# VectorE's order in a graph layer: sums added ahead of the next one-hots, h and variance at the end of an iteration

## The chip, the cores and the metric

The kernel runs on one core of one Trainium2 chip. The metric is the device time of one execution in microseconds, from the first to the last of the work on the core. Times and traces are of the whole program, in float32 with a few small operands in bfloat16.

## The reference

The reference is one layer of a graph network with 6250 nodes of 128 features and 106250 edges of 3 types, then a residual and a layer norm:

```python
src = node_feature[edge_src]
parts = [relu(node_feature)]
for t in range(3):
    msg = relu(src @ W_e[t].T + b_e[t])
    msg = where((edge_type == t)[:, None], msg, 0)
    parts.append(segment_sum(msg, edge_dst, num_segments=N))
agg = concatenate(parts, axis=1)
for t in range(3):
    o = agg @ W_n[t].T + b_n[t]
    updated = where((node_type == t)[:, None], o, updated)
x = layernorm(x + (updated + node_feature))
```

So every edge brings a message of its source node, chosen by the edge's type; a node sums its messages by type; each node then takes one of three linear maps of its 512 sums and features, adds twice its own features, and is normalised over its 128 features.

## The kernel before

**Stages.** A first stage multiplies all nodes by the three edge matrices, applies the ReLU and stores the rows in a table in DRAM, 3 rows a node. Meanwhile VectorE sorts the edges: those with the same source and destination (self edges) are handled apart, and so are edges from a dense range of nodes and a remainder that is computed from x directly. Then the main loop runs 45 iterations, j = 0 to 44 (`NI`).

**An iteration.** It takes 14 chunks of 128 edges in four groups of 3, 4, 3 and 4 (`SLOTS`). For each chunk GpSimd issues one indirect gather of 128 table rows into the tile `msg` (a part of the tile `tab`, under whose name the trace lists it), L618. There is one buffer for each chunk of an iteration; GpSimd may gather into a group's buffers again once TensorE has summed the group (`group_summed`). TensorE multiplies each chunk with a one-hot matrix (`hot`, in the tile `work`), which places the edge's message at its destination and type in a window of 42 nodes: one sum of 126 columns a group, in one of two PSUM banks (`sum_group`, L1497). VectorE makes the one-hots of the next iteration (`one_hot`, L1099) and adds a finished sum into the accumulator `acc` in SBUF (`add_sums`, L1108). TensorE may write a bank again once VectorE has added the sum before the last (`added`).

**Beside the groups** an iteration has: 128 dense edges (VectorE's one-hots L1178; TensorE's `dense_turn` L1514; VectorE's `dense_mask` L1187; TensorE's `dense_make` L1527 and L1529; ScalarE's ReLU L746; TensorE's `dense_sum` L1536; VectorE's `dense_add` L1210), and, up to iteration 36, a part of the remainder (`early_...`, L1146 to L1153, L1467 to L1487). On TensorE the order is written by hand: sum 0, dense make, sum 1, dense sum, sum 2, the linear map of tile j-2, sum 3, dense turn of the next iteration.

**Finishing a tile of 128 nodes.** `finish_acc` (L1252) writes the sums of tile j-2 to `stage`; TensorE's `linear_open` and `linear_types` (L1567 to L1576) multiply it; `finish_h` adds twice the features and picks the node's type (h, L1221 and three times L1224), and takes mean and variance (L1227, L1229); ScalarE takes the square root (`finish_sd`, L781); `finish_y` (L1235, L1237) normalises, and SyncE stores. There is one buffer each for h, the variance and the root; TensorE's `linear_open` of a tile waits for the variance of the tile before (`fin_var`). In the kernel before, the linear map of tile j-2 runs in iteration j, and its h in iteration j+1 behind the add of sum 1; in the last iteration, `more=False`, the h of tile 41 stands at its head.

**Extra tiles.** Iterations 38 to 41 each also finish one of the last tiles of the graph (`extra`), with buffers of its own (z = 1). Its whole finish, h, root and output, stands on VectorE behind the iteration's groups. Behind iteration 2 VectorE also runs `judge` (small steps that decide whether the data fit the fast path), behind iteration 5 `decide`.

At the head of each iteration VectorE loads 4 or 5 registers with the windows' places (`load_bases`), and then runs `dense_mask`. Every engine works through its own queue in the order of the program.

Of the kernel before, what the change touches and what calls it, by code (L numbers as in the profile page):

```python
# [139 lines left out]
def build(nc, x, src, dst, etype, ntype, w_e, b_e, w_n, b_n, out):  # L140
# [5 lines left out]
    with ExitStack() as ctx:  # L146
# [500 lines left out]
        def _(act):  # L647
# [108 lines left out]
            def finish_x(nth, z=0, first=False):  # L756
                act.wait_ge(fin_xt[z], nth + 1)
                if not first:
                    act.wait_ge(fin_lin[z], nth)
                act.activation(stage[z][:, 0, :], ps[:, FIN_XT_PS[z], 0:P], ACT.Relu).then_inc(stage_xt[z], 1)  # L760
# [18 lines left out]
            def finish_sd(nth, z=0):  # L779
                act.wait_ge(fin_var[z], nth + 1)  # L780
                act.activation(sd[z][:, :], mv[z][:, 1:2], ACT.Sqrt, bias=eps[:, :]).then_inc(fin_sd[z], 1)  # L781

            def iteration(j, early=False, fin=True, extra=None, last=False):

                if last:
                    finish_sd(j - 3)
                    mask_selfs(ORDER[KE], 1)
                    finish_x(KE, 1)
                if extra is not None:
                    mask_selfs(ORDER[extra], 1)  # L790
                    finish_x(extra, 1, first=extra == 0)
                if j > 0:
                    dense_relu(j if j > 1 else 0)
                if early:
                    early_copy(j)
                if j > 2 and not last:
                    finish_sd(j - 3)
                if fin:
                    mask_selfs(j - 1)
                    finish_x(j - 1, first=isinstance(j, int) and j == 1)  # L800
                if j == 1:
                    dense_relu(1)
                if last:
                    finish_sd(j - 2)
                if extra is not None:
                    finish_sd(extra, 1)
                if last:
                    finish_sd(j - 1)
                    finish_sd(KE, 1)
# [24 lines left out]
        def _(dve):  # L834
# [260 lines left out]
            def one_hot(j, g):  # L1095

                first, n = FIRST_COLUMN[g], SLOTS[g]
                keys = key_t[:, j, first:first + n].rearrange("p (c o q) -> p c o q", o=1, q=1)
                dve.tensor_tensor(hot[:, first:first + n, :].rearrange("p c (t w) -> p c t w", w=WIN),  # L1099
                                  keys.broadcast_to((P, n, T, WIN)),  # L1100
                                  iota_win.rearrange("p (o t) w -> p o t w", o=1).broadcast_to((P, n, T, WIN)),
                                  ALU.is_equal).then_inc(hot_ready, 1)

            def add_sums(nth, base):

                cols = acc[:, :, bass.ds(base, WIN)]
                dve.wait_ge(added, nth)
                dve.tensor_tensor(cols, sums_bank(nth).rearrange("p (t c) -> p t c", t=T), cols, ALU.add  # L1108
                                  ).then_inc(added, 1)
# [107 lines left out]
            def finish_h(tile, nth, z=0, slot=None):  # L1217

                x_tile = xg[:, at(tile if slot is None else slot), :].rearrange("p a d -> p (a d)")
                dve.wait_ge(fin_xt[z], nth + 1)  # L1220
                fin_link(dve.tensor_tensor(h[z][:, :], x_tile, x_tile, ALU.add), nth, z, 1)  # L1221
                dve.wait_ge(fin_lin[z], nth + 1)  # L1222
                for t in range(T):
                    fin_link(dve.scalar_tensor_tensor(h[z][:, :], ps[:, LIN_PS[z], t * D:(t + 1) * D],  # L1224
                                                      mask[:, t, at(tile)], h[z][:, :], ALU.mult, ALU.add),
                             nth, z, t + 2)
                fin_link(dve.bn_stats(bnst[z][:, :], h[z][:, :]), nth, z, T + 2)  # L1227
                hold(dve)
                dve.bn_aggr(mv[z][:, :], bnst[z][:, :]).then_inc(fin_var[z], 1)  # L1229
# [26 lines left out]
            def iteration(j, extra=None, more=True):  # L1256
                bases_of = load_bases(j, 0 < j <= NE)
                if j == 1:
                    dense_mask(0)
                if j > 1:  # L1260
                    dense_mask(j)
                if not more:
                    finish_acc(j - 2, j - 2, 0, sums_ahead(j), j)
                    finish_h(j - 3, j - 3)
                for g in range(NG):
                    dve.wait_ge(group_summed, NG * j + g + 1)
                    if more:
                        one_hot(j + 1, g)
                    if g == 1 and j > 1:
                        dve.wait_ge(stage_acc[0], j - 1)  # L1270
                    if g == FIN + 1 and not more:
                        dve.wait_ge(stage_acc[0], j)
                    if g == FIN and extra is not None:
                        dve.wait_ge(stage_acc[1], extra + 1)
                    if g == (FIN if j == 1 else FIN + 1) and j > 0:
                        dve.wait_ge(d_added, 2 * (j + 1 if j > 1 else j))
                    if g == 0 and j == 2:
                        dve.wait_ge(d_added, 2 * j)
                    add_sums(sums_ahead(j, g), bases_of[g])
                    if g == 0:  # L1280
                        if j > 1 and more:
                            finish_acc(j - 2, j - 2, 0, sums_ahead(j), j)
                        if j > 1:
                            dense_hot(j)
                        if j == 1:
                            dense_hot(0)
                        if 0 < j <= NE:
                            early_select(j - 1)
                        if j > 2 and not more:
                            finish_y(j - 3, j - 3)  # L1290
                    if g == 1:
                        if j > 2 and more:
                            finish_h(j - 3, j - 3)
                        if 0 < j <= NE:
                            early_add(j - 1, bases_of[NG])
                        if j < NE:
                            early_hot(j)
                        if j == 1:
                            first_of = load_bases(0, False)
                            dense_add(0, sums_ahead(j, FIN), (first_of[0], first_of[2]))  # L1300
                            dense_onehot(1)
                        if not more:
                            dve.wait_ge(fin_y[0], j - 2)
                            finish_h(j - 2, j - 2)
                        if extra is not None:
                            finish_acc(ORDER[extra], extra, 1, sums_ahead(j, g) + 1, j)
                    if g == FIN:
                        if j > 1:
                            dense_add(j, sums_ahead(j, g) + 1, (bases_of[0], bases_of[2]))
                        if j == 1:  # L1310
                            dense_mask(1)
                            dense_hot(1)
                            self_masks()
                        if j > 2 and more:
                            finish_y(j - 3, j - 3)
                        if j > 1 and more:
                            dense_onehot(j + 1)
                        if not more:
                            finish_y(j - 2, j - 2)
                            finish_acc(j - 1, j - 1, 0, sums_ahead(j, g) + 1, NI)  # L1320
                    if g == FIN + 1:
                        if j == 1:
                            dense_add(1, sums_ahead(j, g) + 1, (bases_of[0], bases_of[2]))
                        if j < 2:
                            dense_onehot(j + 1 if j else 0)
                if not more:
                    finish_acc(ORDER[KE], KE, 1, ALL_SUMS, NI)
                if extra is not None:
                    finish(ORDER[extra], extra, 1)
                if not more:  # L1330
                    dve.wait_ge(fin_y[0], j - 1)
                    finish_h(j - 1, j - 1)
                    finish_h(ORDER[KE], KE, 1)
                    finish_y(j - 1, j - 1)
                    finish_y(ORDER[KE], KE, 1)
# [378 lines left out]
```

## Time and profile before

| what | value |
|---|---|
| median of 3 runs | 922.81 us (921.47 to 926.05) |
| the profiled execution, its own time | 921.16 us |
| its span | 919.4 us |
| mean granted clock of TensorE | 0.932 |
| instructions | 13056 |

The span runs from the first to the last instruction in the profile; the time of the execution is a little longer. In the rows below, PE is TensorE's matmuls, DVE VectorE, ACT ScalarE, POOL GpSimd. A row of the timeline gives start and duration in us, engine, line, operation, output and inputs, and in brackets the idle time of the engine just ahead and what released it. "x8" merges eight records of the same kind that follow each other, and the duration is then that of all. A granted clock of 1.00 is 2.4 GHz, of 0.50 1.2 GHz; a number between is a mean over the stretch.

### The profile page before, as it was taken

What the parts mean: (1) busy time and instruction counts of PE and PEld (TensorE: products, weight loads), DVE (VectorE), ACT (ScalarE), POOL (GpSimd) and SP (SyncE); (2) the same over time, 40 slices, a digit from 0 to 9 for tenths busy, and PEclk for the clock granted to TensorE, in tenths of its full rate; (3) what the DMA queues carried; (4) which work ended last, traced back from release to release, by engine and by line L of the source; (5) the groups of instructions that cost most, each with busy time, mean ns of one, the idle gap of its engine ahead of it and who ended that gap; (6) DMA issues with size and microseconds to landing.
All of it is one profiled execution on the core that took longest, in us unless ns stands there. A gap on an engine that the chain in (4) does not pass through costs nothing. (4 is left out here: it accounts for less than half of the span.)

```text
span 919.4 us, 13056 instructions
## 1 busy us (share of the span) xinstructions
PE 715.4 (78%) x4200; PEld 564.5 (61%) x4200; DVE 678.8 (74%) x1498; ACT 150.4 (16%) x397; POOL 681.1 (74%) x718
## 2 busy tenths in 40 slices
PE   5692048898888788789788788888878878888876
PEld 3361036777776666677666666666666666666754
DVE  6999985688877777768776786777777666567563
ACT  3393000021111010111111111111111011111111
POOL 7887777577777777777777777777777777777771
PEclk9796577999999999989999999999999999999899
DMA  8586233344334324334334333334334344333320
GB/s 252 157 309 186 57 83 84 81 70 113 84 79 112 84 79 111 84 80 111 84 81 110 84 81 110 86 79 110 87 79 124 87 119 112 79 83 110 78 67 26
DMA packets 65777, 94.03 MB, mean 102 GB/s; under 512 B 16497, under 2 KB 49233, under 8 KB 65711
## 3 DMA queue, kind: packets, MB, share of 16 engines
q0 software_dynamic: 22432, 45.99, 20.5%
q1 hardware_dynamic: 40577, 43.14, 15.8%
q10 hardware_dynamic: 2702, 4.08, 1.4%
q8 instruction: 34, 0.56, 0.2%
q14 instruction: 32, 0.26, 0.1%
HBM read 80.23 MB, written 12.92 MB: 101 GB/s over the span
## 5 line engine op out<-in xcount | busy, mean ns | idle before, releaser
L618 POOL DMA_INDIRECT tab<-message_table,idx_t x630 | 596.3, 947 | 198.4 <-issue 195.9
L1497 PE MATMUL ps<-work,tab 128*128 128x126 f32 x1260 | 185.9, 290 | 117.0 <-DMA tab<-message_table,idx_t 114.0
L1497 PEld LDWEIGHTS ps<-work,tab 128*128 128x128 f32 x1260 | 165.2, 200 | 146.8 <-issue 138.0
L1099 DVE TENSOR_TENSOR work<-key_t,ps 128x378 f32<-128x378 f32 (+1 forms) x180 | 109.7, 611 | 110.9 <-PE ps L1497 106.5
L1576 PE MATMUL ps<-wn_t,stage 128*128 128x384 f32 x294 | 104.3, 492 | 2.2 <-DVE stage L1252 2.2
L1527 PE MATMUL ps<-we_t,order_f 128*128 128x128 f32 x540 | 89.5, 306 | 18.1 <-DVE order_f L1187 17.9
L1187 DVE TENSOR_TENSOR order_f<-ps,dst_raw 128x768 f32<-128x768 f32 x45 | 43.1, 958 | 71.0 <-PE ps L1514 66.6
L614 POOL DMA_INDIRECT xg<-in_x,esrc_t x67 | 78.7, 1175 | 20.4 <-issue 18.0
L1527 PEld LDWEIGHTS ps<-we_t,order_f 128*128 128x128 f32 x540 | 73.7, 207 | 25.6 <-DVE order_f L1187 22.3
L1576 PEld LDWEIGHTS ps<-wn_t,stage 128*128 128x128 f32 x294 | 55.8, 192 | 41.3 <-issue 3.4
L1108 DVE TENSOR_TENSOR acc<-ps,acc 128x126 f32 x216 | 61.2, 283 | 11.9 <-PE ps L1497 11.0
L746 ACT ACTIVATE dense_f<-ps 128x256 f32<-128x256 f32 x45 | 17.3, 384 | 315.2 <-PE ps L1529 315.2
L1514 PE MATMUL ps<-first_wide,tab 128*128 128x128 f32 x450 | 60.0, 282 | 3.4 <-DVE first_wide L1178 3.4
L1514 PE MATMUL ps<-dense_f,tab 128*128 128x128 f32 x450 | 58.5, 278 | 0.0
L1514 PEld LDWEIGHTS ps<-first_wide,tab 128*128 128x128 f32 x450 | 55.8, 198 | 4.2 <-DVE acc L1210 2.3
L1477 PE MATMUL ps<-we_t,xst 128*128 128x384 f32 x142 | 56.1, 520 | 0.0
L1224 DVE SCALAR_TENSOR_TENSOR h<-ps,mask,h 128x128 f32<-128x128 f32 x147 | 51.6, 351 | 5.5 <-PE ps L1576 0.2
L1514 PEld LDWEIGHTS ps<-dense_f,tab 128*128 128x128 f32 x450 | 55.0, 195 | 0.0
L781 ACT ACTIVATE sd<-mv,eps 128x1 f32<-128x1 f32 x49 | 14.4, 295 | 228.1 <-DVE mv L1229 228.1
L1429 PE MATMUL ps<-we_t,work 128*128 128x384 f32 x98 | 43.6, 529 | 3.3 <-DVEq L856 3.3
L776 ACT ACTIVATE wn_raw<-wn_raw,smask 128x128 f32<-128x128 f32 x132 | 42.7, 386 | 8.8 <-DVE smask L1039 8.8
L1210 DVE TENSOR_TENSOR acc<-ps,acc 128x216 f32 x90 | 34.5, 383 | 12.3 <-PE ps L1536 6.7
(228 smaller groups left out, 938.9 us busy)
## 6 DMA issues: line engine op xcount, KB each, us to landing
tab<-message_table,idx_t POOLq DMA_INDIRECT x630, 2.6
message_table<-tab SPq DMA_DIRECT2D x24, 384.0 KB, 3.7
dst_raw<-dense_types SPq DMA_DIRECT2D x45, 192.0 KB
wn_raw<-message_table SPq DMA_DIRECT2D x22, 384.0 KB, 3.5
src_wide<-dense_lists SPq DMA_DIRECT2D x45, 128.0 KB
xg<-in_x SPq DMA_DIRECT2D x11, 256.0 KB, 3.8
work<-in_x ACTq DMA_DIRECT2D x10, 256.0 KB
out<-xg SPq DMA_DIRECT2D x10, 256.0 KB
```

Source lines behind the costliest of these rows:

```text
L614: pool.indirect_dma_start(xg[:, q, :], None, x, bass.IndirectOffsetOnAxis(ap=rows, axis=0)).then_inc(x_gathered, 16)
L618: pool.indirect_dma_start(msg[:, slot, :], None, table, bass.IndirectOffsetOnAxis(ap=rows, axis=0)).then_inc(signal, 16)
L1099: dve.tensor_tensor(hot[:, first:first + n, :].rearrange("p c (t w) -> p c t w", w=WIN), keys.broadcast_to((P, n, T, WIN)), iota_win.rearr ...
L1108: dve.tensor_tensor(cols, sums_bank(nth).rearrange("p (t c) -> p t c", t=T), cols, ALU.add).then_inc(added, 1)
L1187: dve.tensor_tensor(dxm, dxt_ps.rearrange("p i (o e) -> p i o e", o=1).broadcast_to((P, 2, T, P)), dtypes[:, j % 2, :].rearrange("p (i t e ...
L1224: fin_link(dve.scalar_tensor_tensor(h[z][:, :], ps[:, LIN_PS[z], t * D:(t + 1) * D], mask[:, t, at(tile)], h[z][:, :], ALU.mult, ALU.add), ...
L1429: pe.matmul(ps[:, MSG_PS + i, 0:T * D], xt[:, par, i, :], we_t[:, :], start=True, stop=False)
L1477: ins = pe.matmul(ps[:, E_MSG_PS[c], 0:T * D], xst[:, c, :], we_t[:, :], start=True, stop=True)
L1497: ins = pe.matmul(sums_bank(nth), msg[:, column, :], hot[:, column, :], start=(c == 0), stop=(c == n - 1))
L1514: ins = pe.matmul(dxt_ps[:, :, s * DENSE:(s + 1) * DENSE], dx[:, (SETS - 1 - s) * DT + k, :], donehot[s][:, k, :, :], start=(k == 0), stop ...
L1527: pe.matmul(dmsg_ps[:, side, :], dxm[:, side, t, :], we_t[:, t * D:(t + 1) * D], start=(t == 0), stop=False)
L1576: ins = pe.matmul(lin, stage[z][:, i, :], wn_t[:, i, :], start=False, stop=(i == T))
```

## The change

VectorE's queue and one place on ScalarE's are reordered; no operation, buffer, transfer or signal is added or taken away but one wait on VectorE for its own earlier step. In each group the add of the sum comes ahead of the one-hots of the next iteration, and not behind. The h and variance of tile j-2 are made at the end of iteration j, behind group 3's add and one-hots and ahead of `judge`, `decide` or an extra tile's finish; before, they were made in iteration j+1. In the last iteration the step for tile 41 falls away, since iteration 43 has done it. ScalarE's square root of tile j-3 goes ahead of the other work of iteration j.

```diff
 ScalarE, iteration(j)
+                if j > 2 and not last:
+                    finish_sd(j - 3)
                 if extra is not None:
                     mask_selfs(ORDER[extra], 1)
                     finish_x(extra, 1, first=extra == 0)
...
                 if early:
                     early_copy(j)
-                if j > 2 and not last:
-                    finish_sd(j - 3)
 VectorE, iteration(j)
                 if not more:
                     finish_acc(j - 2, j - 2, 0, sums_ahead(j), j)
-                    finish_h(j - 3, j - 3)
                 for g in range(NG):
                     dve.wait_ge(group_summed, NG * j + g + 1)
-                    if more:
-                        one_hot(j + 1, g)
...
                     add_sums(sums_ahead(j, g), bases_of[g])
+                    if more:
+                        one_hot(j + 1, g)
...
                     if g == 1:
-                        if j > 2 and more:
-                            finish_h(j - 3, j - 3)
                         if 0 < j <= NE:
                             early_add(j - 1, bases_of[NG])
...
                         if j < 2:
                             dense_onehot(j + 1 if j else 0)
+                        if j > 1 and more:
+                            dve.wait_ge(fin_y[0], j - 2)
+                            finish_h(j - 2, j - 2)
```

## Rows read from the trace of the kernel before

**Rows 1.** The page: busy time of the engines, and GpSimd's gathers among the groups

```profile
PE 715.4 (78%) x4200; PEld 564.5 (61%) x4200; DVE 678.8 (74%) x1498; ACT 150.4 (16%) x397; POOL 681.1 (74%) x718
...
L618 POOL DMA_INDIRECT tab<-message_table,idx_t x630 | 596.3, 947 | 198.4 <-issue 195.9
```

**Rows 2.** Timeline of GpSimd: the two gathers that start late

```profile
166.47 0.95 POOL L618 DMA_INDIRECT tab<-message_table,idx_t  x1 [6.58 <-issue]
...
187.81 0.95 POOL L618 DMA_INDIRECT tab<-message_table,idx_t  x1 [0.38 <-PE ps L1497]
```

**Rows 3.** Timeline behind the judgement: the mask of iteration 3 and TensorE's wait

```profile
181.62 0.96 DVE L1187 TENSOR_TENSOR order_f<-ps,dst_raw 128x768 f32<-128x768 f32 x1 [1.15 <-issue]
...
182.63 0.94 PE L1527 MATMUL ps<-we_t,order_f 128*128 128x128 f32 x6 [2.19 <-DVE order_f L1187]
```

**Rows 4.** Timeline of iteration 4: mask, start and end of the h block, sum 3

```profile
197.08 0.96 DVE L1187 TENSOR_TENSOR order_f<-ps,dst_raw 128x768 f32<-128x768 f32 x1 [1.68 <-PE ps L1514]
...
203.31 0.28 DVE L1221 TENSOR_TENSOR h<-xg 128x128 f32<-128x128 f32 x1
...
205.38 0.29 DVE L1108 TENSOR_TENSOR acc<-ps,acc 128x126 f32 x1
...
208.74 1.05 PE L1497 MATMUL ps<-work,tab 128*128 128x126 f32 x8
```

**Rows 5.** Timeline of iterations 38 to 42: sums, dense matmuls, the extra tile's end, masks

```profile
799.13 1.05 PE L1497 MATMUL ps<-work,tab 128*128 128x126 f32 x8
...
805.74 0.94 PE L1527 MATMUL ps<-we_t,order_f 128*128 128x128 f32 x6 [1.63 <-DVE order_f L1187]
...
816.82 1.05 PE L1497 MATMUL ps<-work,tab 128*128 128x126 f32 x8
...
840.89 0.94 PE L1527 MATMUL ps<-we_t,order_f 128*128 128x128 f32 x6 [2.33 <-DVE order_f L1187]
...
852.67 1.05 PE L1497 MATMUL ps<-work,tab 128*128 128x126 f32 x8
...
856.12 0.83 PE L1497 MATMUL ps<-work,tab 128*128 128x126 f32 x6
856.43 0.18 DVE L1229 BATCH_NORM_AGGREGATE mv<-bnst 128x2 f32<-128x6 f32 x1
...
857.17 0.34 DVE L1237 TENSOR_SCALAR xg<-h,mv,rstd 128x128 f32<-128x128 f32 x1
858.26 0.96 DVE L1187 TENSOR_TENSOR order_f<-ps,dst_raw 128x768 f32<-128x768 f32 x1 [0.74 <-issue]
...
859.27 1.14 PE L1527 MATMUL ps<-we_t,order_f 128*128 128x128 f32 x6 [2.32 <-DVE order_f L1187]
```

**Rows 6.** Timeline of TensorE in iteration 43: dense matmuls and sum 3

```profile
874.98 0.94 PE L1527 MATMUL ps<-we_t,order_f 128*128 128x128 f32 x6 [0.38 <-DVE order_f L1187]
...
886.19 1.13 PE L1497 MATMUL ps<-work,tab 128*128 128x126 f32 x8 [1.32 <-DMA tab<-message_table,idx_t]
```

**Rows 7.** Waits of TensorE from 874 to 888 us: total, times, longest

```profile
PE ps L1497 <- DMA tab<-message_table,idx_t: 3.5, 3, 1.8
```

**Rows 8.** Timeline: a long wait in iteration 36, and the head of the last iteration

```profile
753.22 0.90 PE L1497 MATMUL ps<-work,tab 128*128 128x126 f32 x6 [3.58 <-DMA tab<-message_table,idx_t]
...
889.92 0.96 DVE L1187 TENSOR_TENSOR order_f<-ps,dst_raw 128x768 f32<-128x768 f32 x1 [1.68 <-PE ps L1514]
...
893.46 0.32 PE L1567 MATMUL ps<-bn_parts,pick_parts 128*128 128x384 bf16 x1 [2.64 <-DVE mv L1229]
```

**Rows 9.** Stretches: length, TensorE's busy time (records), granted clock, DMA share, GB/s

```profile
182.00:188.00 6.00, 5.37 (x29) 0.72 0.65 47
...
753.00:761.00 8.00, 7.78 (x35) 0.57 0.25 70
860.00:867.00 7.00, 6.99 (x28) 0.52 0.52 133
894.00:898.00 4.00, 3.63 (x8) 0.57 0.28 77
```

## The prediction

> **What bounds the kernel now.** I read the page's groups first, then GpSimd's timeline, then TensorE's and VectorE's timeline where GpSimd was late and at the end. Iteration j is a pass of the main loop; its four sums on TensorE are sum 0 to sum 3. The engines' busy shares lie close together (TensorE 78%, VectorE and GpSimd 74% each) and say little. GpSimd's group says more: 630 gathers of 947 ns, with 198.4 us idle ahead of them, nearly all released by "issue" and by no engine [rows 1]. Without the one stop of 6.3 us below, that is (596.3 + 198.4 - 6.3) / 630 = 1.251 us a gather, or 17.52 us for the 14 of an iteration. In the timeline the reader is to see two late gathers among many that stand 1.25 us apart: the queue stood still once, 6.58 us ahead of 166.47, and waited once for a sum by a hair, 0.38 us ahead of 187.81 where 0.30 is usual [rows 2]. After that no wait on TensorE in GpSimd's timeline reaches 0.38 us. So the middle of the kernel runs at GpSimd's pace, and a longer or shorter way on VectorE is seen in the time only where TensorE is late with a sum whose gather buffer GpSimd wants back, or behind the last gather.
>
> **The adds ahead of the one-hots.** The same two instructions change places 4 times an iteration; the add ends some 0.5 us earlier. In the middle TensorE then waits for gathers all the same, and ahead of 166.47 the late chain goes through other work of VectorE, ScalarE and TensorE. I take 0, with 0 to -0.5 us in the range; the pair as a whole takes as long as before, so what follows it is not later.
>
> **h and variance at the end of an iteration.** The block takes 2.07 us of VectorE, from its first add at 203.31 to the next instruction at 205.38 [rows 4]. It leaves the stretch between sums 1 and 2, where TensorE has other matmuls, and goes behind the add of sum 3. Queued behind it on VectorE there: the judgement in iteration 2, the decision in iteration 5, the finish of an extra tile in iterations 38 to 41, and always the register loads and the dense mask of the next iteration (L1187). TensorE's dense matmuls (L1527) wait for that mask, and all sums but sum 0 stand behind them. ScalarE's square root goes to the head of its iteration and finds its input there: 0. SyncE's stores and loads wait for the same signals as before: 0.
>
> *Start.* In iteration 3 the mask starts 1.15 us after the judgement, and TensorE has waited 2.19 us for it [rows 3]; sum 1 behind it is the one that GpSimd met by a hair at 187.81 [rows 2]. There is no cover: +2.07 us, paid by every later gather.
>
> *Middle.* From mask to the end of sum 3 an iteration that waits for no gather takes 12.71 us (197.08 to 208.74 + 1.05) [rows 4]. Then come add, one-hot, block and register loads. The kernel before shows this sequence in an extra iteration: 4.54 us from the end of sum 3 (852.67 + 1.05) to the mask at 858.26. Of these, 0.74 us (856.43 to 857.17) are the way to the extra tile's output, which a plain iteration lacks [rows 5]: 3.8 us, and I take 0.2 for a fifth register. 12.71 + 4.0 = 16.7 us is under 17.52, so TensorE still catches up, by 0.8 us an iteration. Price 0; what it costs if that cover is gone is the last rival.
>
> *Extra tiles, iterations 38 to 41.* Here the block comes on top of the extra tile's own. Before: sum 3 to mask 4.54, mask to dense matmuls 1.01 (858.26 to 859.27), dense matmuls to the end of sum 3 12.13 (805.74 to 816.82 + 1.05) [rows 5]. That is 17.68 us, already over GpSimd's 17.52. Inside the 12.13 us TensorE's matmuls stand nearly back to back, so taking the block out of there gives nothing. After: 6.61 + 1.01 + 12.13 = 19.75 us. So TensorE and VectorE set the pace from the end of sum 3 of iteration 38 on (799.13 + 1.05 = 800.18 [rows 5]), and I sum the rest as one chain:
> - to the mask of iteration 39, 6.61; to the mask of 42, three times 19.75 = 59.25.
> - two plain iterations: 1.01 + 8.84 + 3.80 = 13.65 each, 27.30 together. The 8.84 is 874.98 to 886.19 + 1.13 [rows 6], less the 3.5 us of waits for gathers in it [rows 7].
> - the last part: 29.48 us before, from the mask at 889.92 to the end at 919.40. There the block of tile 41 stood ahead of everything; TensorE waited 2.64 us for its variance [rows 8] and ran on at 1.2 GHz, which lost some 1.56 us [rows 9]. Both go: 25.28 us.
>
> Sum 118.4 us, against 119.2 before (919.40 - 800.18): -0.8 us. At a full clock the last part pays for the extra tiles.
>
> *The clock.* In iterations 39 to 42 TensorE waits longer for the mask. Before, sum 0 ends at 856.12 + 0.83 = 856.95 and the dense matmuls start 2.32 us later [rows 5]; after, 2.07 more, about 4.4 us, four times in a row. Behind idle times of 2.19, 2.32, 3.58 and 2.64 us [rows 3, 5, 8] the granted clock fell to the 1.2 GHz level; the means over these stretches are 0.72, 0.52, 0.57 and 0.57. Busy time times the missing share of the clock gives what each lost: 1.50, 3.36, 3.35 and 1.56 us, mean 2.44 [rows 9]. One idle time, 2.33 us ahead of 840.89 [rows 5], left the clock at 2.4 GHz. Four falls: +9.8 us, from 0 (none) to 13.4 (four of the longest).
>
> The Trainium skill, "TensorE: Matmul & The Clock Gate", section "HAM oscillation — how this bites in real kernels", tells of a loop whose wait brings the low clock back in every pass, so that it is paid each time and not once. By that rule the sum keeps the four falls; paid once, the change would come to +3.7 us. The rows agree so far as a fall came back behind each of the longer waits.
>
> **The sum.** +2.07 - 0.8 + 9.8 = +11.1 us. The profiled execution took 921.16 us (span 919.40, 1.76 around it), 1.65 under the median of three; on it the sum gives 932.3, on the median 933.9. I say 933.
>
> **The rivals.**
> 1. *Forecast, 0.63:* 927 to 942. The low end has two falls. The high end has four of the longest and some 4 us from falls in iterations 4 to 10, where GpSimd starts without slack and TensorE waits some 1.8 us for each mask (4.0 + 1.01, less the 3.23 from the end of sum 3 at 853.72 to that of sum 0 at 856.95 [rows 5]).
> 2. *GpSimd's queue carries the time, 0.22:* the longer waits bring the clock down once or never, and the rest cancels: +2.07 - 0.8 and 0 to 2.4, or 922.4 on the profiled execution to 926.5 on the median. For it: the wait of 2.33 us with a full clock. Against it: all waits that were longer.
> 3. *Faster, 0.07:* the last part decides. If TensorE holds 17.5 us in the extra iterations after all, and the judgement's delay is met by an equal gain at the start (where GpSimd stood for 6.58 us [rows 2]), what is left is the 2.64 + 1.56 us behind the last gathers: -4.2, or 917 to 918.6. It decides from the point at which VectorE finds 2.2 us of the 19.75 idle, which these rows don't show; against it stand the 17.68 us before with a block less.
> 4. *The loop turns slower than the queue, 0.08:* 0.8 us more than my 16.7 and a plain iteration passes 17.52; then each of some 33 costs. At 18.0 us that is 0.5 x 33 = 16 on top of the forecast: 945 to 955.
>
> The Trainium skill, "Perfetto Trace Analysis", section "Identifying the Most-Contended Engine", looks for the engine with the highest occupancy and improves that one first. The change alters the order of VectorE's work and no engine's occupancy, so by this rule the time stays at 922.8; its chance is within the second rival's. The waits ahead of 187.81 and of 893.46 [rows 2, 8], which hang on the order alone, speak against it.
>
> **How the numbers follow.** 933 is the forecast's own sum. The range, 921 to 942, takes in the forecast and the second rival and leaves out the third and the fourth, 15 in 100. A measurement of this kernel can tell about 0.5% from no change, 4.6 us. Slower than 927.4 are the forecast, nearly whole, and the fourth: 0.68. Within are the second and the rims of the first and third: 0.25. Faster than 918.2 is the third alone: 0.07.
>
> **What would show it.** In the trace of the changed kernel: (a) the gather at 187.81 some 2 us later, with about 2.4 us of wait ahead of it; (b) masks in the middle still 17.5 us apart; (c) in iterations 39 to 42 masks 20 to 23 us apart, TensorE idle some 4.4 us ahead of L1527, and a granted clock of 0.5 behind it; (d) GpSimd waiting for sums of iterations 41 and 42; (e) no wait of TensorE for the variance at the head of the last iteration. The forecast is wrong if (c) shows a full clock or masks 18 us apart, and far off if (b) fails.

## The result, and the profile after

The changed kernel takes 931.79 us in the median (925.63 to 934.03), the kernel before beside it 921.65: a ratio of 1.0106 with a 95% interval of 1.0083 to 1.0130, or +9.8 us (7.6 to 12.0). The profiled execution took 932.42 us, its span is 930.6 us and the mean granted clock 0.911 (before 0.932). 933 was forecast, as slower.

Three lines of the page, and VectorE's mask among the groups by line (busy time, mean ns, then the idle time just ahead and what ended it), of the changed kernel:

```profile
PE 724.1 (78%) x4200; PEld 579.7 (62%) x4200; DVE 673.9 (72%) x1498; ACT 149.4 (16%) x397; POOL 678.7 (73%) x718
...
PEclk9796577999899999899998999998999999977799
...
L618 POOL DMA_INDIRECT tab<-message_table,idx_t x630 | 594.6, 944 | 213.7 <-issue 196.3 <-PE ps L1497 17.4
...
L1187 DVE TENSOR_TENSOR order_f<-ps,dst_raw 128x768 f32<-128x768 f32 x45 | 43.1, 958 | 45.6 <-issue 40.3 <-PE ps L1514 5.2
```

The same group of the kernel before:

```profile
L1187 DVE TENSOR_TENSOR order_f<-ps,dst_raw 128x768 f32<-128x768 f32 x45 | 43.1, 958 | 71.0 <-PE ps L1514 66.6 <-issue 4.3
```

The busy shares have hardly moved against [rows 1]; what is new is 17.4 us in which GpSimd waits for TensorE's sums (some 2.5 before), and three slices of clock 7 at the end. The mask's group shows where the block went in a plain iteration: VectorE used to wait there for TensorE's dense turn (66.6 us in all), now 5.2. The block fills that wait, and what sticks out of it makes the mask later.

GpSimd's timeline: all gathers behind its stop that waited over 0.6 us, and the last gather.

```profile
169.45 0.95 POOL L618 DMA_INDIRECT tab<-message_table,idx_t  x1 [9.45 <-issue]
...
192.82 0.94 POOL L618 DMA_INDIRECT tab<-message_table,idx_t  x1 [2.44 <-PE ps L1497]
...
861.18 0.94 POOL L618 DMA_INDIRECT tab<-message_table,idx_t  x1 [4.33 <-PE ps L1497]
...
870.72 0.94 POOL L618 DMA_INDIRECT tab<-message_table,idx_t  x1 [1.11 <-PE ps L1497]
...
883.98 0.94 POOL L618 DMA_INDIRECT tab<-message_table,idx_t  x1 [4.84 <-PE ps L1497]
...
913.94 0.94 POOL L618 DMA_INDIRECT tab<-message_table,idx_t  x1 [0.31 <-issue]
```

These rows take the time apart better than the chain of waits does, since every gather is in them. From the end of the stop (the first of these rows, [rows 2] before) to the start of the last gather the kernel before needs 901.00 - 166.47 = 734.5 us (its last gather starts at 901.00), the changed one 913.94 - 169.45 = 744.5; behind the last gather 18.4 and 16.7. So +10.0 for the gathers, -1.7 behind them; a single gather took 944 ns here and 947 before, and what this does to the +10.0 stands under the table below. The other 3.0 us of the profiled difference of 11.2 lie ahead of 166.47 and 169.45. Of them 1.9 stand already in VectorE's setup, ahead of the first changed instruction, and in a second profile of the changed kernel the stop ends at 165.46: chance, not the change.

The mask of iteration 3 and TensorE's wait for it, against [rows 3]; then two masks of the middle:

```profile
186.68 0.96 DVE L1187 TENSOR_TENSOR order_f<-ps,dst_raw 128x768 f32<-128x768 f32 x1 [1.15 <-issue]
...
187.69 1.65 PE L1527 MATMUL ps<-we_t,order_f 128*128 128x128 f32 x6 [4.26 <-DVE order_f L1187]
...
289.47 0.96 DVE L1187 TENSOR_TENSOR order_f<-ps,dst_raw 128x768 f32<-128x768 f32 x1 [1.14 <-issue]
...
306.31 0.96 DVE L1187 TENSOR_TENSOR order_f<-ps,dst_raw 128x768 f32<-128x768 f32 x1 [1.14 <-issue]
```

TensorE waits 4.26 us where it waited 2.19: 2.07 more, as long as the block; and six dense matmuls that took 0.94 us take 1.65, the 1.2 GHz level. In the middle an iteration takes 16.84 us while TensorE catches up, and GpSimd waits for nothing.

Iterations 38 to 44, against [rows 5, 6, 8]: the end of the lead, the masks, and TensorE's dense matmuls behind four of them. The last two rows are the head of the last iteration.

```profile
802.87 1.05 PE L1497 MATMUL ps<-work,tab 128*128 128x126 f32 x8
...
810.50 0.96 DVE L1187 TENSOR_TENSOR order_f<-ps,dst_raw 128x768 f32<-128x768 f32 x1 [0.74 <-issue]
811.51 0.99 PE L1527 MATMUL ps<-we_t,order_f 128*128 128x128 f32 x6 [4.05 <-DVE order_f L1187]
812.65 1.65 PE L1527 MATMUL ps<-we_t,order_f 128*128 128x128 f32 x6
...
832.10 0.96 DVE L1187 TENSOR_TENSOR order_f<-ps,dst_raw 128x768 f32<-128x768 f32 x1
833.11 1.65 PE L1527 MATMUL ps<-we_t,order_f 128*128 128x128 f32 x6 [3.76 <-DVE order_f L1187]
...
854.12 0.96 DVE L1187 TENSOR_TENSOR order_f<-ps,dst_raw 128x768 f32<-128x768 f32 x1 [0.74 <-issue]
855.14 1.65 PE L1527 MATMUL ps<-we_t,order_f 128*128 128x128 f32 x6 [4.42 <-DVE order_f L1187]
...
877.03 0.96 DVE L1187 TENSOR_TENSOR order_f<-ps,dst_raw 128x768 f32<-128x768 f32 x1 [0.74 <-issue]
878.04 1.65 PE L1527 MATMUL ps<-we_t,order_f 128*128 128x128 f32 x6 [4.37 <-DVE order_f L1187]
...
892.94 0.96 DVE L1187 TENSOR_TENSOR order_f<-ps,dst_raw 128x768 f32<-128x768 f32 x1 [0.93 <-issue]
...
905.43 0.32 PE L1567 MATMUL ps<-bn_parts,pick_parts 128*128 128x384 bf16 x1
905.59 0.96 DVE L1187 TENSOR_TENSOR order_f<-ps,dst_raw 128x768 f32<-128x768 f32 x1 [0.31 <-issue]
```

The masks stand 21.60, 22.02 and 22.91 us apart. Six dense matmuls that took 0.94 us before [rows 5] take 1.65 behind waits of 3.76 to 4.42, at 811.51 from the second half on: the low level in four iterations running. In the last iteration L1567 no longer waits for the variance.

### The profile page after: what moved, and what is told of

It is laid out like the page before. It is cut to its first block and busy times, and to the rows that moved or that the text cites. A ratio compares the mean times of both kernels' runs of the same rounds, so it can differ in the third digit from the quotient of the medians.

```text
span 930.6 us, 13184 instructions
## 1 busy us (share of the span) xinstructions
PE 724.1 (78%) x4200; PEld 579.7 (62%) x4200; DVE 673.9 (72%) x1498; ACT 149.4 (16%) x397; POOL 678.7 (73%) x718
## 5 line engine op out<-in xcount | busy, mean ns | idle before, releaser
L1497 PE MATMUL ps<-work,tab 128*128 128x126 f32 x1260 | 188.7, 294 | 60.8 <-DMA tab<-message_table,idx_t 31.1
L1497 PEld LDWEIGHTS ps<-work,tab 128*128 128x128 f32 x1260 | 173.2, 208 | 78.8 <-issue 46.3
L1527 PE MATMUL ps<-we_t,order_f 128*128 128x128 f32 x540 | 99.7, 330 | 73.0 <-DVE order_f L1187 73.0
L1527 PEld LDWEIGHTS ps<-we_t,order_f 128*128 128x128 f32 x540 | 80.8, 224 | 83.8 <-DVE order_f L1187 80.2
L760 ACT ACTIVATE stage<-ps 128x128 f32<-128x128 f32 x49 | 13.6, 277 | 305.5 <-PE ps L1558 305.5
L1487 PE MATMUL ps<-ehot,esel 128*128 128x126 f32 x142 | 26.5, 312 | 27.9 <-DVE esel L1153 27.9
```

Source lines behind the costliest of these rows:

```text
L1497: ins = pe.matmul(sums_bank(nth), msg[:, column, :], hot[:, column, :], start=(c == 0), stop=(c == n - 1))
L1527: pe.matmul(dmsg_ps[:, side, :], dxm[:, side, t, :], we_t[:, t * D:(t + 1) * D], start=(t == 0), stop=False)
```

## The experiments

All times are against the kernel before on the same chip, in the same series. In the profile of each I take the four numbers of GpSimd's timeline as above:

| kernel | time to before, us (95%) | stop ends | last gather | between | behind it to the end |
|---|---|---|---|---|---|
| before | | 166.47 | 901.00 | 734.5 | 18.4 |
| changed | +9.8 (7.6 to 12.0) | 169.45 | 913.94 | 744.5 | 16.7 |
| changed, again | +8.7 (7.2 to 10.4) | 165.46 | 909.33 | 743.9 | 16.9 |
| adds_only | +1.4 (-0.5 to 3.1) | 166.82 | 901.56 | 734.7 | 22.4 |
| h_only | +7.0 (4.2 to 9.7) | 167.41 | 911.91 | 744.5 | 16.2 |
| extra_old | +0.7 (-0.8 to 2.2) | 167.34 | 905.28 | 737.9 | 20.1 |
| mask_first | +115 (113 to 118) | | | | |
| clock_fill | -0.4 (-1.5 to 0.7) | 166.95 | 903.07 | 736.1 | 14.6 |
| no_start | +8.4 (6.7 to 10.0) | 167.38 | 907.96 | 740.6 | 16.6 |
| tail_only | -4.0 (-5.5 to -2.5) | 165.89 | 898.92 | 733.0 | 15.3 |
| start_block | +6.2 (3.8 to 8.5) | 166.66 | 904.86 | 738.2 | 19.3 |
| after_late | +0.8 (-0.5 to 2.2) | 165.71 | 902.14 | 736.4 | 15.1 |
| tail_late | -2.7 (-4.2 to -1.1) | 166.03 | 899.01 | 733.0 | 14.5 |
| tail_fill | -3.4 (-5.1 to -1.7) | 165.63 | 898.83 | 733.2 | 14.6 |

(A ratio of 1.0095, for example, times the 920.23 us of before in that series is +8.7.)

One difference in the column "between" is not the change's. By the pages a gather takes 946 to 947 ns in before, adds_only, h_only and extra_old, and 944 to 945 in all others; what sets this is not shown. Call the gather at 187.81 in [rows 2] the one that closes the start; 570 more follow it. Where none of these waited over 0.8 us, they took 713.2 to 713.4 us in before, adds_only and extra_old, and 711.6 to 712.0 in clock_fill, start_block, after_late, tail_only, tail_late and tail_fill. So a kernel of the second kind looks some 1.4 us better beside before than it is: at equal gathers the +10.0 of the changed kernel is some +11.4, and tail_only's 733.0 is no gain.

And each profile is one execution. Those of adds_only (925.82 us) and extra_old (927.21) are the slowest of their kernel's runs, that of h_only (929.86) the second slowest of six, and that of no_start (926.37) the fastest of six.

**The two parts apart.** adds_only is before with the first part:

```diff
                     dve.wait_ge(group_summed, NG * j + g + 1)
-                    if more:
-                        one_hot(j + 1, g)
...
                     add_sums(sums_ahead(j, g), bases_of[g])
+                    if more:
+                        one_hot(j + 1, g)
```

> The kernel before with one part of the change: in each group the add of the sum stands ahead of the next one-hots; h and variance stay where they were. My theory: no difference, 0 with -0.5 to +0.5 us against the kernel before (some 921.6), since in the middle TensorE waits for gathers all the same and the pair of instructions takes as long as before. Rival, that this order makes the cost of the change: +6 to +10 us.

921.48 us to 920.09, ratio 1.0015 (0.9995 to 1.0034): 0 is within the interval, the median lies beyond the +0.5 that was expected. h_only is the changed kernel with this edit undone.

> The kernel before with the other part of the change: h and variance at the end of the iteration (and ScalarE's root at the head of the next); the one-hots stay ahead of the adds. My theory: the whole cost is here, +9 to +11 us against the kernel before, as in the changed kernel (931.8). In the extra iterations the add of sum 3 stands behind the one-hots, 0.5 us later, which changes nothing of the time to the next mask. Rival, that the order of adds and one-hots makes the cost: 0 to +3.

926.32 us, ratio 1.0076 (1.0046 to 1.0105): the median is below the +9 to +11 that was expected, which the interval reaches. The cost is with h and variance. That its 744.5 us between stop and last gather equal the changed kernel's is chance: its gathers are slower, and its waits of over 0.6 us for sums shorter (11.4 us in all, 12.7 in the changed kernel). Whether the adds' order brings the 1.4 us to the changed kernel's cost, the intervals leave open. In the profile of adds_only the gathers took 0.2 us more than before; its other 4.0 us lie behind the last gather, and the last section comes back to them.

**Where along the kernel.** extra_old takes the changed kernel's move back in iterations 38 to 41 alone (the root on ScalarE likewise):

```diff
+                        if EXTRA_AT < j <= EXTRA_AT + KE:
+                            finish_h(j - 3, j - 3)
...
-                        if j > 1 and more:
+                        if j > 1 and more and not EXTRA_AT <= j < EXTRA_AT + KE:
                             dve.wait_ge(fin_y[0], j - 2)
                             finish_h(j - 2, j - 2)
```

> The changed kernel, but the h and variance of the tiles of iterations 38 to 41 (those that also finish an extra tile) are made where the kernel before makes them, behind the add of sum 1 one iteration later. My theory, that the price of the change lies in these four iterations: what stays is the judgement's delay, +2.07, and the gain behind the last gathers, -4.2, so -2.1 against the kernel before, some 919.5 (918 to 922), and masks of iterations 39 to 42 some 17.5 to 18 apart. Rival, that the block at the end of the iteration costs in the plain iterations too, or that the start costs what the change costs: +5 or more, over 926.

920.10 us to 920.09, ratio 1.0008 (0.9991 to 1.0024). So these four iterations hold nearly the whole price: 8 to 9 us go with them, 38 other blocks stay. The other expectation, masks 17.5 to 18 us apart, failed in the profiled execution, the slowest of 13: the masks of iterations 39 to 42 stand 19.8, 20.3 and 20.3 us apart, at a granted clock of 0.54 to 0.60 behind waits of 1.81 to 2.43 us, as in adds_only (last section). That 0.7 and not -2.1 came out is explained in part: the start cost 3.2 us in this profile and not 2.07 (24.50 us from the stop to the gather that closes it, before 21.34), which makes -1.0 of the -2.1. The rest is open.

no_start leaves out the block behind iteration 2 (h of tile 0 is made where it was before), and clock_fill gives TensorE matmuls to do while it waits; the changed kernel ran again beside them.

```diff
 no_start
-                        if j > 1 and more:
+                        if j > 2 and more:
 clock_fill, TensorE, ahead of dense_make(j)
+                        if isinstance(j, int) and EXTRA_AT < j <= EXTRA_AT + KE:
+                            ahead = sums_ahead(j, 1)
+                            pe.wait_ge(added, ahead - len(AGG) + 1)
+                            for _ in range(20):
+                                pe.matmul(sums_bank(ahead), ident[:, :], ident[:, 0:T * WIN], start=True, stop=True)
```

> The changed kernel once more, beside the next three on the same chip. As measured before, +10 us against the kernel before (+8 to +12).

928.47 us to 920.23, ratio 1.0095 (1.0078 to 1.0113).

> The changed kernel, but iteration 2 makes no h: that of tile 0 is made in iteration 3 behind the add of sum 1, as in the kernel before, so the judgement and the mask of iteration 3 come 2.07 us earlier. My theory, that every later gather pays this delay: -2.1 us against the changed kernel (-1 to -3.5). Rival, that the start has slack and the whole cost arises from iteration 38 on: 0.

928.40 us, ratio 1.0091 (1.0073 to 1.0109): by the medians 0.1 us, not 2.1. In its profile the gather that closes the start does come back, 21.45 us behind the end of the stop (before 21.34, changed 23.37 and 24.50):

```profile
167.38 0.95 POOL L618 DMA_INDIRECT tab<-message_table,idx_t  x1 [8.56 <-issue]
...
188.83 0.94 POOL L618 DMA_INDIRECT tab<-message_table,idx_t  x1 [0.53 <-PE ps L1501]
```

and the last gather is 3.3 to 3.9 us earlier, counted from the stop. The medians and the profile, which is of the fastest of the six executions, don't agree here, so the price of the start was asked the other way round, in start_block below.

> The changed kernel; in iterations 39 to 42 TensorE multiplies 20 times 128x126 in float32, into a bank that sum 1 overwrites afterwards, ahead of its wait for the mask. At 0.157 us each (0.94 us for six, as ahead) that fills 3.1 of the 4 us that TensorE waits there; the results are not used. My theory, that each of the four waits costs some 2.4 us of lower clock: the clock stays at 2.4 GHz, extra iterations take 19.75 us and not 22.2, and the time falls by 9 us against the changed kernel (6 to 10), to +0 to +2 against the kernel before. Rival, that the low clock behind these waits hides beside VectorE's work and the longer way of VectorE alone makes the cost: 0 against the changed kernel, or up to +4 if the added matmuls run at the low clock.

919.88 us, ratio 0.9996 (0.9984 to 1.0008): 8.6 us under the changed kernel of the same series, by added work alone. The mean granted clock of iterations 39 to 42 behind the mask (third number from the end), first changed, then clock_fill:

```profile
811.00:822.00 11.00, 10.48 (x45) 8.42 (x46) 4.83 (x12) 1.42 (x5) 8.38 (x9) 0.69 0.22 54
833.00:843.00 10.00, 9.89 (x44) 8.33 (x45) 4.09 (x11) 1.42 (x5) 7.56 (x9) 0.67 0.20 52
855.00:866.00 11.00, 10.86 (x44) 8.84 (x45) 4.16 (x11) 1.42 (x5) 5.32 (x6) 0.62 0.30 86
878.00:889.00 11.00, 10.96 (x52) 9.13 (x53) 5.79 (x14) 1.53 (x5) 4.74 (x6) 0.73 0.30 85
```

```profile
809.00:820.00 11.00, 11.00 (x67) 8.58 (x67) 7.32 (x16) 1.69 (x6) 8.26 (x10) 1.00 0.27 74
828.00:838.00 10.00, 10.00 (x64) 7.98 (x63) 6.47 (x16) 1.61 (x6) 7.56 (x8) 1.00 0.21 54
847.00:857.00 10.00, 10.00 (x62) 7.91 (x61) 6.73 (x16) 1.52 (x6) 7.56 (x9) 1.00 0.37 108
866.00:877.00 11.00, 11.00 (x77) 9.38 (x76) 7.93 (x19) 1.53 (x5) 8.26 (x10) 1.00 0.39 109
```

The fill itself was mis-sized. Each of the 20 matmuls is two records in the trace:

```profile
805.80 4.63 PE L1626 MATMUL ps<-ident 128*128 128x126 f32 x40
...
809.04 0.96 DVE L1187 TENSOR_TENSOR order_f<-ps,dst_raw 128x768 f32<-128x768 f32 x1 [0.74 <-issue]
```

4.63 us instead of 3.1, so it ends 0.43 us behind the mask here (810.43 to 810.00), and 0.76, 0.15 and 0.11 us behind it in the other three iterations. Even so the masks stand 18.6, 19.5 and 19.1 us apart. No gather waits there any more.

**The gain alone, and two ways to more.** tail_only is before with one move, the h of tile 41:

```diff
                 if not more:
                     finish_acc(j - 2, j - 2, 0, sums_ahead(j), j)
-                    finish_h(j - 3, j - 3)
...
                             dense_onehot(j + 1 if j else 0)
+                        if j == NI - 2:
+                            dve.wait_ge(fin_y[0], j - 2)
+                            finish_h(j - 2, j - 2)
```

> The kernel before with one move alone: h and variance of tile 41 are made at the end of iteration 43 and no longer at the head of the last. My theory, that this is the gain in the change: TensorE's wait of 2.64 us for the variance and the low clock behind it (1.56 us) go, -4.2 us against the kernel before (-2.5 to -5). Rival, that the last part is carried by VectorE's or ScalarE's work and not by this wait: 0 (-0.5 to +1).

915.90 us to 920.23, ratio 0.9956 (0.9940 to 0.9973). In its last iteration the linear map starts 0.18 us behind the variance's end and ahead of the mask:

```profile
888.83 0.18 DVE L1229 BATCH_NORM_AGGREGATE mv<-bnst 128x2 f32<-128x6 f32 x1
889.19 0.33 PE L1569 MATMUL ps<-bn_parts,pick_parts 128*128 128x384 bf16 x1
889.32 0.96 DVE L1187 TENSOR_TENSOR order_f<-ps,dst_raw 128x768 f32<-128x768 f32 x1 [0.31 <-issue]
```

This version beats both kernels. tail_late adds a move of the extra tile's finish into the next iteration; tail_fill adds 12 of clock_fill's matmuls.

```diff
 tail_late: tail_only, and (root and linear_open move along)
-                if extra is not None:
-                    finish(ORDER[extra], extra, 1)
...
                     if g == 1:
+                        if EXTRA_AT < j <= EXTRA_AT + KE:
+                            finish_h(ORDER[j - 1 - EXTRA_AT], j - 1 - EXTRA_AT, 1)
...
                     if g == FIN:
+                        if EXTRA_AT < j <= EXTRA_AT + KE:
+                            finish_y(ORDER[j - 1 - EXTRA_AT], j - 1 - EXTRA_AT, 1)
 tail_fill: tail_only, and clock_fill's lines with range(12)
```

> The kernel of tail_only, and besides h, root and output of an extra tile are made one iteration later, behind the adds of sums 1 and 2, so that nothing of the extra tile stands between sum 3 and the next mask in iterations 38 to 41. My theory, that the way from sum 3 to the mask is what costs there: TensorE's waits for the mask in iterations 39 to 42 fall from 2.1 to 2.4 us to under 1, the clock stays at 2.4 GHz, masks 17.5 us apart, and what tail_only loses to the low clock in these iterations (its masks stand 20.4, 19.9 and 19.2 us apart) goes as far as the gathers don't hold: -2 to -4 us against tail_only, -6 to -8 against the kernel before. Rival, that the same work costs as much behind sums 1 and 2, since TensorE's next step waits for it there too: 0 or more against tail_only.

> The kernel of tail_only, with 12 added matmuls of 128x126 (1.9 us at 0.157 each) ahead of TensorE's wait for the mask in iterations 39 to 42, as in clock_fill; results not used. My theory, that waits of 2.1 to 2.4 us bring the low clock in some executions of the kernel before as well: the time falls by 2 to 4 us against tail_only. Rival, that in the kernel without the block these falls cost nothing, since gathers hold TensorE up behind them: 0.

916.61 and 915.73 us to 918.79, ratios 0.9971 (0.9954 to 0.9988) and 0.9963 (0.9945 to 0.9982). The theory fell on the size: neither is better than tail_only. The table says why. tail_only's gathers already run from the stop to the last one in 733.0 us without a long wait for a sum; 733.0 and 733.2 is what the other two need. Behind the last gather 0.7 to 0.8 us are left, within the intervals. TensorE's waits for the mask did fall to 0.38 us in tail_late, so they were there to be removed, and cost almost nothing in that kernel. What the gathers hold up anyway is free.

after_late is the changed kernel with tail_late's move.

> The changed kernel with the same move of the extra tiles' finish. Now the way from sum 3 to the mask in iterations 38 to 41 holds the block of h and variance alone, as in the plain iterations. My theory, that the change costs only where the block stands on top of the extra tile's finish: masks of iterations 39 to 42 some 17 to 18 us apart, -8 to -10 us against the changed kernel, so -2 to +2 against the kernel before (what stays is the start, the gain of the last part and the adds). Rival, that the block at this place costs in these iterations by itself: +4 or more against the kernel before.

919.52 us, ratio 1.0009 (0.9995 to 1.0024), as expected: with the block alone behind sum 3, and not on top of an extra tile's finish, iterations 38 to 41 cost nothing that these runs show. Beside tail_late it takes 2.9 us more (medians 919.52 and 916.61); in the profiles, between stop and last gather, 736.4 to 733.0. That is the start: 24.50 us from the stop to the gather that closes it, 21.22 in tail_late. The 570 gathers behind it take 711.9 and 711.8 us.

**The start, and the order behind sum 3.** start_block puts 13 adds of unused result ahead of the judgement of the kernel before:

```diff
                 if j == BAD_AT - 1:
+                    for _ in range(13):
+                        link(dve.tensor_tensor(h[1][:, :], ident[:, :], ident[:, :], ALU.add))
                     judge()
```

> The kernel before, with 13 adds of 128x128 (some 4.0 us, twice the block of the change) on VectorE behind iteration 2, ahead of the judgement; their result is not used. My theory, that the start has no slack and every later gather pays: +4 us against the kernel before (+3 to +6, the upper end with a fall of the clock). Rival, that what is lost at the start is won back before the end: 0 to +1.

925.83 us, ratio 1.0067 (1.0041 to 1.0092), just above the +3 to +6 that were expected. Two rows of its timeline, the mask of iteration 3 and the gather that closes the start:

```profile
186.13 0.96 DVE L1187 TENSOR_TENSOR order_f<-ps,dst_raw 128x768 f32<-128x768 f32 x1 [1.15 <-issue]
...
193.03 0.94 POOL L618 DMA_INDIRECT tab<-message_table,idx_t  x1 [5.31 <-PE ps L1499]
```

From the stop (166.66) to this gather 26.37 us, before 21.34: 5.0 more. The gathers behind it take 711.8 us, as in tail_only, so nothing of this is won back; the table shows only +3.7 because the gathers of before are the slower ones. The start has no slack. That no_start's time doesn't show it stays open; after_late and extra_old, which keep the start's delay, come out 4.8 and 4.7 us above tail_only, against the 3.2 us that the start takes in their profiles.

mask_first keeps every instruction of the changed kernel and takes the next mask ahead of the block.

```diff
                         if j > 1 and more:
+                            dense_mask(j + 1)
                             dve.wait_ge(fin_y[0], j - 2)
                             finish_h(j - 2, j - 2)
```

> The changed kernel, but the dense mask of iteration j+1 is taken ahead of h and variance of tile j-2 (and so ahead of the judgement, the decision and an extra tile's finish too). VectorE's work is the same. My theory, that the block costs only because the mask is queued behind it: the mask comes some 2 us behind the end of sum 3, an extra iteration takes some 15 us from mask to mask where no gather is waited for, GpSimd's queue carries the time to its end, and the gain of the last part is left, -4.2 against the kernel before, some 917.4 (916 to 920); no wait over 2.3 us of TensorE for a mask. Rival, that the block costs wherever it stands at the end of an iteration, since the adds behind it come later too: 921 or more.

1035.03 us to 920.09, ratio 1.1254: the rival held, and by far more than it said. One iteration, on VectorE and TensorE:

```profile
326.47 1.05 PE L1498 MATMUL ps<-work,tab 128*128 128x126 f32 x8
...
330.13 0.96 DVE L1187 TENSOR_TENSOR order_f<-ps,dst_raw 128x768 f32<-128x768 f32 x1 [1.59 <-PE ps L1515]
...
331.00 0.28 DVE L1221 TENSOR_TENSOR h<-xg 128x128 f32<-128x128 f32 x1
...
334.64 0.29 DVE L1108 TENSOR_TENSOR acc<-ps,acc 128x126 f32 x1 [1.58 <-issue]
...
335.30 0.55 DVE L1252 TENSOR_TENSOR stage<-acc,ps 128x384 f32<-128x384 f32 x1
...
335.99 0.41 PE L1468 MATMUL ps<-ident,xg 128*128 128x128 f32 x2 [2.74 <-DVE stage L1252]
336.26 2.00 PE L1498 MATMUL ps<-work,tab 128*128 128x126 f32 x8
```

VectorE now waits 1.59 us for the dense turn with nothing to do, then mask, block and 1.58 us of register loads stand one behind the other ahead of the add of sum 0 and of `finish_acc` (L1252). TensorE has a further step behind that, the transposes of L1468, and sum 1 is behind them. It runs at the low level (2.00 us for what took 1.05). Masks stand 20.7 us apart from iteration 5 to 20, against GpSimd's 17.5: 3.2 us in each of the 36 iterations that have this step would be the 115 us; what the last iterations lose or win back besides was not taken apart.

## Why the prediction was right, point by point

- **The adds first, 0.** Not settled: +1.4 us (-0.5 to 3.1).
- **Start, +2.07.** The mechanism held: the mask 2.07 us later behind iteration 2, GpSimd waiting 2.44 us there. The size was a lower end. From the stop to that gather it is +2.0 us in one profile of the changed kernel (23.37 to 21.34) and +3.2 in the other (24.50). Counted from the stop, the mask is 2.1 us late in both; what differs is how long the low clock lasts behind it. The six dense matmuls run at the low level in both (1.65 us), and the kernel before fell there as well (the second six 1.35 us, mean clock 0.72 [rows 9]). But sum 1 runs at the full clock in the first profile and at the low one in the second:

```profile
191.50 1.05 PE L1497 MATMUL ps<-work,tab 128*128 128x126 f32 x8
```

```profile
187.77 1.91 PE L1497 MATMUL ps<-work,tab 128*128 128x126 f32 x8
```

In its sum the prediction priced the clock from iteration 39 on only; it had no term for a longer fall here.

- **Middle, 0.** Held: 16.8 us where 16.7 was worked out. From iteration 20 to 37 masks stand 17.5 us apart on average, before 17.6. after_late holds the block in every iteration and needs, from the gather that closes the start to the last one, no more than before (902.14 - 190.21 = 711.9 us; tail_late, whose gathers are as long, 711.8, before 713.2). mask_first shows the fourth rival: where the block can't fill VectorE's wait for the dense turn, the loop turns slower than the queue.
- **Extra tiles.** Forecast 19.75 us of way and 2.44 of clock, 22.2 in all; measured 21.60, 22.02 and 22.91, in the second profile 21.00, 21.34 and 22.23. From mask 42 to 43 forecast 16.1, measured 15.91 and 15.94. The way was a little too long: with the clock held up it is 18.6 to 19.5 us, 19.1 on average, though the fill overruns the mask. So a fall costs some 3.1 us in one profile (22.2 - 19.1) and 2.4 in the other (21.5 - 19.1), where 2.44 was forecast.
- **From the end of sum 3 of iteration 38 to the end.** Forecast 128.2 us, measured 930.6 - 803.92 = 126.7. The term that was most off is the plain iteration before the last: 13.65, measured 12.65 (892.94 to 905.59).
- **The last part, -4.2.** Held: tail_only alone gives -4.0 (-5.5 to -2.5).
- **The clock, +9.8.** The mechanism held: without the falls the time is 8.6 us less. The Trainium skill, "TensorE: Matmul & The Clock Gate", section "HAM oscillation — how this bites in real kernels", tells of a wait in a loop that brings the low clock back in every pass; the windows of the changed kernel agree, with 0.62 to 0.73 in each of four iterations.
- **The sum.** +11.1 for +9.8. Part of the agreement of the profiled 932.42 with the forecast's 932.3 is luck: 3.0 us of it lie ahead of the stop. From the stop on, the change costs 8.2 us in one profile (761.2 to 752.9) and 7.8 in the other, some 1.4 us more of each at equal gathers.

Of the rivals, the one that the queue carries the time describes clock_fill: take the low clock away, and the time is that of before. The Trainium skill, "Perfetto Trace Analysis", section "Identifying the Most-Contended Engine", takes the engine with the highest occupancy as the one to improve first. Read as a forecast, as the prediction did, that would have left the time at 922.8: busy shares moved by 2 points at most, the time by 9.8 us. Of the signs, (a), (c), (d) and (e) are in the rows above, and (b) in the averages; the clock of (c) is a mean of 0.62 to 0.73 over 10 to 11 us, so the low level did not last through them.

## What to carry to other kernels

Price an added step on an engine's queue by the first thing that stands behind it, and by the idle time that it fills: the same 2 us cost nothing behind sum 3 in plain iterations, 8 to 9 us for four of them on top of an extra tile's finish, and 115 us one place further back. Where one queue paces the kernel, count from its first to its last instruction and what comes behind that; waits elsewhere, and the low clock that follows them, cost only as far as they stop this queue or lie behind its end. And split a change of mixed effect: here moving the step for one tile alone kept the gain without the cost.

## What was not expected of the hardware

**Waits of a little over 2 us lowered the clock in some cases and not in others.** In adds_only, whose way from sum 3 to the mask is as long as before, TensorE's waits and the windows behind them in iterations 39, 41 and 42 are:

```profile
806.06 1.65 PE L1527 MATMUL ps<-we_t,order_f 128*128 128x128 f32 x6 [2.15 <-DVE order_f L1187]
...
846.08 1.09 PE L1527 MATMUL ps<-we_t,order_f 128*128 128x128 f32 x6 [2.42 <-DVE order_f L1187]
866.33 0.94 PE L1527 MATMUL ps<-we_t,order_f 128*128 128x128 f32 x6 [2.42 <-DVE order_f L1187]
```

```profile
806.00:814.00 8.00, 7.94 (x34) 6.82 (x35) 3.57 (x11) 0.55 (x2) 6.01 (x7) 0.59 0.18 49
846.00:854.00 8.00, 7.92 (x32) 6.48 (x33) 4.07 (x12) 0.55 (x2) 5.99 (x7) 0.57 0.41 116
866.00:874.00 8.00, 7.67 (x32) 6.71 (x32) 4.32 (x12) 0.38 (x1) 5.67 (x6) 0.57 0.43 118
```

The granted clock is 0.57 to 0.59 behind each, where the profile of before shows a full clock behind its wait of 2.33 us at 840.89 [rows 5] and 0.52 behind one of 2.32 us at 859.27 [rows 5, 9]. The masks stand 19.8 to 20.3 us apart, those of before 17.5 to 18.4. No gather waits over 0.66 us for it; the lateness falls behind the last gather (22.4 us instead of 18.4). This execution took 925.82 us, others of the same kernel 915.33 to 924.49 with mean clocks of 0.937 to 0.916. So one profile of a kernel with waits of this length is one draw of several, and that of before is too.

**The start moves by some us from execution to execution,** ahead of all that was changed: GpSimd's stop ended between 165.46 and 169.45 us in the profiles, and these two are of the same kernel.
